# Operand preparation of stage 3 inside the last attention tiles: a home of its own, earlier transposes, scalings on another engine, other places for gates

### Which function is being tuned?

```python
x = x + 0.5 * ffn(layernorm(x));  x = x + attn(layernorm(x));  x = x + 0.5 * ffn(layernorm(x))

def ffn(x):                       # W_r, W_k, W_v: 1024 x 1024; x_prev is x shifted by one token
    xr = mu_r * x + (1 - mu_r) * x_prev
    xk = mu_k * x + (1 - mu_k) * x_prev
    return sigmoid(xr W_r) * (square(relu(xk W_k)) W_v)
# attn: 16 heads of 64, rope, window of 128 to both sides, softmax, output projection
```

### Which lines change?

- Semaphores `mixd_a`, `mixd_c`, `mulk`, `mulr` are added; the difference of `mix_d` raises `mixd_*`.
- The descriptor scratch of the software DMAs is halved to 8192 bytes a partition and every tensor moves down by 8192 bytes. In the room that this gives, `lnfc1` and `lnb` get addresses of their own behind all else.
- `tr_b` loads only the one column of tile 1 that is used, as a plain DMA of 128 x 8 elements of 2 bytes, in slot (4, 5). `tr("c", 2)` is issued in (5, 5) and `tr("c", 3)` in (6, 5), with no wait for the K weights. That wait is taken by DVE in `mix_d("c", 1)`, which now stands in (8, 4).
- The scalings of pairs 1, 2 and 3 go to ACT (`mul_k`, `mul_r`: eight ACTIVATEs each): both for pair 1 in (8, 5) ahead of the exponentials of that slot, for pairs 2 and 3 in (9, 5), (9, 6) and (10, 3), (10, 4) behind them. DVE keeps the additions (`add_k`, `add_r`): (8, 5) ahead of the maxima and (8, 6) for pair 1, (9, 6) and (10, 0) for pair 2, (10, 4) and (10, 5) for pair 3. `mix_d("c", 2)` goes from (9, 3) to (9, 2).
- The value units of pair 1, tile 0, go from (9, 6) to (9, 5) and the W unit of tile 15 from (9, 5) to (9, 6), its store one slot later. The four gates of pair 1 are spread: two in (9, 5) and two in (9, 7), in each slot one ahead of the maxima and one behind.

```diff
-BASE = 16512
+BASE = 8320
@@ b_units
-    elif s in (6, 7):
-        return [("vc", p - 8, s - 6, 0), ("vc", p - 8, s - 6, 1)]
+    elif s == 7 or s == (5 if p == 9 else 6):
+        return [("vc", p - 8, s // 7, 0), ("vc", p - 8, s // 7, 1)]
@@ build_nc
-    nc = bass.Bass("TRN2", target_bir_lowering=False)
+    nc = bass.Bass("TRN2", target_bir_lowering=False, dynamic_dma_scratch_size=8192)
-        ln_fm=[at("lnfc0", [128, 8, 272], F16, C0 + 35072), at("lnfc1", [128, 8, 272], F16, C0)],
+        ln_fm=[at("lnfc0", [128, 8, 272], F16, C0 + 35072), at("lnfc1", [128, 8, 272], F16, U0 + 98176)],
-    lnb = at("lnb", [128, 8, 128], F16, C0 + 12544)
+    lnb = at("lnb", [128, 8, 1], F16, U0 + 102528)
@@ sync_program
-            if st == "c" and p in (1, 2):
-                y.wait_ge(*full(("K", 8, 3) if p == 1 else ("Q", 8, 3)))
+            if st == "c" and p == 2:
+                y.wait_ge(*full(("Q", 8, 3)))
-            y.wait_ge(*full(("K", 8, 3)))
-            y.dma_start(lnb[:, :, :], ln3_d[128:256, :], transpose=True).then_inc(S["tlb"], 16)
+            y.dma_start(lnb[:, :, :], AP(ln3_d.tensor, 255 * DM, [[1, 128], [128, 8], [1, 1]]),
+                        allow_slow_non_contiguous=True).then_inc(S["tlb"], 16)
-                if s == 6 and 1 <= 2 * p - 3 <= 17:
+                if s == (7 if p == 9 else 6) and 1 <= 2 * p - 3 <= 17:
                     store_x2(2 * p - 3)
-                if p == 8 and s == 3:
+                if (p, s) == (4, 5):
                     tr_b()
+                if (p, s) == (5, 5):
                     tr("c", 2)
+                if (p, s) == (6, 5):
                     tr("c", 3)
@@ scalar_program
+        def mul_k(p):
+            B = bufs["c"]
+            xr, xk = B["xr"][place("c", p)], B["xk"][place("c", p)]
+            a.wait_ge(S["mixd_c"], p)
+            if turns("c", p):
+                a.wait_ge(*full(("kc", p - 2, 3)))
+            for c in range(8):
+                last = a.activation(xk[:, c, :], xr[:, c, :], AF.Copy, scale=mu[:, 8 + c:9 + c])
+            last.then_inc(S["mulk"], 1)
+
+        def mul_r(p):
+            xr = bufs["c"]["xr"][place("c", p)]
+            a.wait_ge(S["mulk"], p)
+            for c in range(8):
+                last = a.activation(xr[:, c, :], xr[:, c, :], AF.Copy, scale=mu[:, c:c + 1])
+            last.then_inc(S["mulr"], 1)
+                if (p, s) == (8, 5):
+                    mul_k(1)
+                    mul_r(1)
                 if group(p, s):
                     exps(*group(p, s))
+                if (p, s) in ((9, 5), (10, 3)):
+                    mul_k(p - 7)
+                if (p, s) in ((9, 6), (10, 4)):
+                    mul_r(p - 7)
@@ vector_program
+            elif st == "c" and p == 1:
+                v.wait_ge(*full(("K", 8, 3)))
+        def add_k(p):
+            B = bufs["c"]
+            xk = B["xk"][place("c", p)]
+            v.wait_ge(S["mulk"], p)
+            v.tensor_tensor(xk[:, :, :], xk[:, :, :], B["ln_fm"][place("c", p)][:, :, 16:272], ALU.add
+                            ).then_inc(S["mixk_c"], 1)
+                if (p, s) == (8, 5):
+                    add_k(1)
+                if (p, s) == (9, 5):
+                    gate("c", 1, 0, 0)
+                if (p, s) == (9, 7):
+                    gate("c", 1, 1, 0)
                 if group(p, s):
                     maxima(*group(p, s))
-                if (p, s) == (8, 3):
+                if (p, s) == (8, 4):
                     mix_d("c", 1)
                 if (p, s) == (8, 6):
-                    mix_k("c", 1)
-                if (p, s) == (9, 1):
-                    mix_r("c", 1)
-                if (p, s) == (9, 3):
+                    add_r(1)
+                if (p, s) == (9, 2):
                     mix_d("c", 2)
                 if (p, s) == (9, 5):
-                    mix_k("c", 2)
-                if (p, s) in ((9, 6), (9, 7)):
-                    gates("c", 1, s - 6)
+                    gate("c", 1, 0, 1)
+                if (p, s) == (9, 6):
+                    add_k(2)
+                if (p, s) == (9, 7):
+                    gate("c", 1, 1, 1)
```

More of the change, by code:

```diff
@@ L214, in build_nc @@
     pb = [psum[:, i, :] for i in range(8)]
-    names = ["small", "mus", "late", "gcos", "gwr0", "gwr1", "gwv0", "gwv1", "gwo",
+    names = ["small", "mixd_a", "mixd_c", "mulk", "mulr", "mus", "late", "gcos", "gwr0", "gwr1", "gwv0", "gwv1", "gwo",
              "dve", "pool", "const", "vones", "bias",
@@ L837, in mix_d @@
                 v.wait_ge(S["tlb"], 16)
-                step(v.tensor_scalar(prev, AP(lnb, 127, [[1024, 128], [128, 8], [1, 1]]), bsel[:, 0:1], None, ALU.mult))
+                step(v.tensor_scalar(prev, lnb[:, :, :], bsel[:, 0:1], None, ALU.mult))
             else:
@@ L850, in mix_d @@
                 v.wait_ge(*full(("Q", 8, 3)))
+            elif st == "c" and p == 1:
+                v.wait_ge(*full(("K", 8, 3)))
             v.wait_ge(S["dve"], own[0])
-            step(v.tensor_tensor(xr[:, :, :], lf[:, :, 16:272], lf[:, :, 15:271], ALU.subtract))
-            v.wait_ge(S["dve"], own[0])
+            v.tensor_tensor(xr[:, :, :], lf[:, :, 16:272], lf[:, :, 15:271], ALU.subtract).then_inc(S[f"mixd_{st}"], 1)
+            v.wait_ge(S[f"mixd_{st}"], pidx(st, p) + 1)
         def mix_k(st, p):
@@ L873, in mix_r, with add_r @@
             v.tensor_tensor(xr[:, :, :], xr[:, :, :], lf[:, :, 16:272], ALU.add).then_inc(S[f"mixr_{st}"], 1)
+        def add_k(p):
[4 more added lines that the diff above has]
+                            ).then_inc(S["mixk_c"], 1)
+        def add_r(p):
+            B = bufs["c"]
+            xr = B["xr"][place("c", p)]
+            v.wait_ge(S["mulr"], p)
+            v.tensor_tensor(xr[:, :, :], xr[:, :, :], B["ln_fm"][place("c", p)][:, :, 16:272], ALU.add
+                            ).then_inc(S["mixr_c"], 1)
         def square(st, p, u):
@@ L1077, in vector_program @@
                 if (p, s) == (10, 4):
-                    mix_k("c", 3)
+                    add_k(3)
                 if (p, s) == (10, 5):
-                    mix_r("c", 3)
+                    add_r(3)
                 if (p, s) == (10, 6):
```

2 lines of the change are left out of this document (1 added, 1 removed).

### What does the profiler show before the change?

How to read it: one execution, slowest core, us unless ns; L and a number is a source line. 1 busy time by engine, 2 the same in 40 slices (tenths; PEclk the granted TensorE clock), 3 DMA queues, 4 the chain that set the end, 5 groups by cost and what they waited for, 6 DMA issues and landing times.

```text
span 759.4 us, 17777 instructions; the slowest of 8 cores (749.3 to 759.4 us)
## 1 busy us (share of the span) xinstructions
PE 693.5 (91%) x5586; PEld 424.9 (56%) x5586; DVE 567.9 (75%) x1162; ACT 375.8 (49%) x691; POOL 299.7 (39%) x360
## 2 busy tenths in 40 slices
PE   1899999999999889999999999995696899999997
PEld 0674556666667566566656565653442545666653
DVE  3883978899945478888888887775787767677863
ACT  3543265545445566676767667662463213332131
POOL 4410232313210295979898989692700001111000
PEclk9999999999999999999999999997899999999999
DMA  9999789996941379999889999887698864432422
GB/s 202 172 176 166 190 213 235 213 188 131 186 151 43 55 121 162 188 183 188 177 190 168 203 172 184 166 167 130 121 188 160 193 152 139 139 94 109 132 55 84
DMA packets 207498, 119.37 MB, mean 157 GB/s; under 512 B 175152, under 2 KB 190000, under 8 KB 207408
## 3 DMA queue, kind: packets, MB, share of 16 engines
q1 hardware_dynamic: 191392, 103.30, 61.7%
q0 software_dynamic: 16016, 14.94, 15.1%
HBM read 57.40 MB, written 32.77 MB: 119 GB/s over the span
## 4 chain that ended last, share of the span: by engine, by line
PE 61%; DVE 18%; issue 8%; DMA 6%; ACT 3%; SPq 1%; POOL 1%; DVEq 1%; ACTq 0%; POOLq 0%
PE psum L1162 12%; PE psum L1116 11%; PE psum L1128 10%; PE psum L1140 9%; PE psum L1174 7%; PE psum L1154 5%; PE psum L1223 3%; PE psum L1206 3%; DVE nmx L989 3%; DVE psum L885 3%; ACT P L703 2%; DMA atfm<-attm 2%; DVE xkc L861 2%; DVE xrc L870 1%; DVE bn L803 1%
## 5 line engine op out<-in xcount | busy, mean ns | idle before, releaser
L703 ACT ACTIVATE P<-psum,nmx 128x384 bf16<-128x384 f32 x272 | 135.7, 584 | 118.3 <-DVE nmx L989 113.9
L274 POOL TENSOR_SCALAR mv<-mv 128x1 f32<-128x1 f32 x53 | 15.2, 286 | 330.1 <-DVE mv L806 224.5
L989 DVE TENSOR_REDUCE nmx<-psum 128x2 f32<-128x768 f32 x136 | 123.4, 948 | 18.5 <-PE psum L1206 17.8
L340 POOL TENSOR_TENSOR rt<-raw,cosr 128x512 f16<-128x512 f16 x60 | 72.6, 1210 | 62.1 <-ACT raw L676 55.1
L998 DVE TENSOR_TENSOR P<-P,masks 128x1024 bf16<-128x1024 bf16 x68 | 62.6, 920 | 28.9 <-ACT P L703 28.6
L343 POOL TENSOR_TENSOR rt<-raw,sinr 128x512 f16<-128x512 f16 x60 | 77.6, 1294 | 0.0
L1116 PE MATMUL psum<-xka,wk 128*128 128x256 f16 x576 | 67.3, 279 | 5.9 <-DVE xka L864 5.9
L676 ACT ACTIVATE raw<-psum,qkb_sb 128x256 f16<-128x256 f32 (+1 forms) x144 | 58.6, 483 | 23.0 <-PE psum L1162 19.3
L1174 PE MATMUL psum<-wo,atfm 128*128 128x512 f16 x272 | 65.8, 386 | 3.1 <-DMA atfm<-attm 3.1
L1116 PE MATMUL psum<-xkc,wk 128*128 128x256 f16 x512 | 60.1, 279 | 8.6 <-DVE xkc L864 5.8
L1162 PE MATMUL psum<-l2f,wqk 128*128 128x256 f16 x576 | 66.5, 275 | 0.2 <-DMA l2f<-ln 0.2
(11 more groups left out here) (96 smaller groups left out, 1030.5 us busy)
## 6 DMA issues: line engine op xcount, KB each, us to landing
xa<-x SPq DMA_DIRECT2D x18, 512.0 KB, 10.4
x<-xa SPq DMA_DIRECT2D x17, 512.0 KB, 3.7
xp<-x SPq DMA_DIRECT2D x17, 512.0 KB, 5.3
x<-xp SPq DMA_DIRECT2D x17, 512.0 KB, 4.1
xc<-x SPq DMA_DIRECT2D x16, 512.0 KB, 4.8
...
```

What stands on the lines that cost most here:

```text
L340: g.tensor_tensor(AP(rt[0], ofs, tok(1)), AP(src, ofs, tok(1)), AP(cosr, 256 * tab + ofs, [[512, 128], [0, 2], [1, 128 * n]]), ALU.mult)
L703: a.activation(P[n % 2][:, 384 * j:384 * (j + 1)], pb[j][:, 0:384], AF.Exp, bias=nmx[:, i:i + 1]).then_inc(S[f"ev{j}"], 1)
L989: v.tensor_reduce(nmx[:, 4 * (n % 2) + 2 * b:4 * (n % 2) + 2 * b + 2], AP(psum, 1024 * b, [[4096, 128], [512, 2], [1, 384]]), AX.X, ALU.ma ...
```

### How fast was the old version?

| | |
|---|---|
| time before, median of 3 runs | 759.47 us (759.12 to 760.66) |
| profiled execution: its time / span of its slowest core | 761.08 us / 759.4 us |
| spans of the 8 cores | 749.3 to 759.4 us |
| busy: PE, DVE, ACT, POOL | 693.5, 567.9, 375.8, 299.7 us |
| PE busy from 420 to 505 us | 84.19 of 85 us |
| PE busy from 505 to 605 us | 75.5 of 100 us |

### What was predicted before the run?

PE bounds the kernel, with holes and clock falls from 510 to 600 us on core 0. Gone 34.2 us, new 13.9, net 20.3 off the median 759.47: forecast 739.1 us, range 732 to 748.

### Did it help?

The kernel now needs 1.5% less time.

| | before | after |
|---|---|---|
| median time | 759.30 us (759.02 to 760.66, 4 runs) | 747.76 us (746.33 to 749.85, 4 runs) |
| ratio | | 0.985 [0.983, 0.987] |
| profiled execution: time / span of its slowest core | 761.08 / 759.4 us (core 0) | 747.95 / 746.4 us (core 2) |
| span of core 0 | 759.4 us | 736.4 us |
| mean of the 8 spans, profiled execution | 752.8 us | 740.2 us |

What follows compares the result with a forecast made beforehand.

Steps and rivals of the forecast that it cites:

- Pair 1 prepared early: Ahead of scores (8, 5), 8.35 us and 2.9 of clock go; new 5.0 hole ahead of (8, 6), plus 2.3 clock.
- Second hole: Ahead of the first `kc` unit: 5.84 us and 2.25 of clock go; the 1.32 ahead of `rc` goes too.
- W(15) later, and PT: Ahead of W(15), 2.49 us and 1.5 of clock go; late PT leaves a new 2.0 ahead of scores (9, 5).
- Gates: Around (9, 7) to W(16): new waits of 1.1, 0.2 and 1.8, 3.1 us instead of 4.13 + 1.6 + 2.20.
- Pair 7: At the end, DVE's stage 3 loop starts 1.65 us earlier, taking 1.0 of the 1.74 us hole.
- Scratch: Halved descriptor scratch: bounds 0 and 5 us, taken as 0.
- Early DMAs: Column load and two transposes in (4, 5) to (6, 5), behind each slot's PT: cost put at 0.5 us.
- The step that failed: Last step of the sum: core 0's net 20.3 us, subtracted from the median of 759.47, gives 739.1.
- Rival 1: DMA waits on PT and output transposes in stage 3 take the holes' place: 748 us, chance 0.17.
- Rival 2: Only the first hole is mended; ACT's 16 scalings run on and `kc` is late again: 748 us, chance 0.06.
- rival 3: Better: `mix_d` not held by POOL, clock holds, PT lands in time: 733 us, chance 0.14.
- Rival 4: Slower than before: DMAs in (4, 5) to (6, 5) push PT, 20.7 us in all: 759.5 us, chance 0.05.

Runs made afterwards that it cites:

- e1: Kernel before with only the smaller scratch, own addresses for `lnfc1` and `lnb`, three early DMAs and `mix_d` in (8, 4): 756.4 us, ratio 0.993.
- e3: Changed kernel with the loads of x for tiles 4 and 5 moved from (9, 2) to (10, 1): 750.48 us, ratio 0.987.
- f2: Changed kernel with pair 1's scalings in small pieces, `add_r` in (9, 1), and pair 3's transposes moved from (9, 6) to (9, 7): 742.1 to 745.3 us.
- e8: Kernel before with only the descriptor scratch halved and all tensors moved down: 759.84 us, ratio 0.999.
- f0: Changed kernel run again, unaltered, on a third chip: 744.0 and 748.3 us.
- the control: Kernel before run again, unchanged, as an experiment: 760.1 us, ratio 0.998.

### Why was the prediction right, and where it was wrong?

**Pair 1 prepared early: right, and partly by two errors that cancel.** Both old holes and their clock went. The new hole was priced at 4.8 and rounded to 5.0; it is 4.70 to 4.73 on all eight cores. The links hold too: `mix_d` ended 4.7 us behind the scores of (8, 4) where 5.3 were put, the scalings took 6.7 where 6.1 were put, and the two errors of 0.6 cancel. By the Trainium skill (ScalarE: Activation LUTs, What ACT_TABLE_LOAD costs) the spacing was an estimate of 0.40 us, against 0.37 from my row; eight ACTIVATEs took 3.30 us, which is seven times 0.40 and 0.49 for the last. The trace agrees with it. The clock behind cost 1.75 and the slower scores and product 0.6 on core 0: 2.4, put at 2.3 (on core 2 it cost 2.9).

**Second hole, `rc`: right.** `add_k` took 1.23 us, both first units run without a wait. e1 shows that this part is a cause of its own.

**W(15) later, and PT: right in kind, of a size that no single core tells.** 2.0 us were put ahead of (9, 5). Core 0 has 0.34, core 2 has 4.15, two cores have none and the others 0.35 to 2.58. The rows had said less than was read from them: the 0.7 us of core 6 before stands a slot later, ahead of (9, 6), and core 2 had 0.90 ahead of (9, 5). The cause I named, an issue of 5.6 us behind two loads, is shown by e3.

**Gates: the sum right, the releasers wrong.** 3.1 us were put; core 0 has 1.14 + 0.70 + 1.10 = 2.94. The 1.8 ahead of W(16) was to be a gate of DVE. It was `atfm`, 1.1 to 2.0 us on each core, issued behind the two transposes of pair 3, and f2 shows it. The 0.2 of a `kc` unit is in truth 0.70 ahead of a weighted product, released by DVE's normalise. That the sum is met on core 0 is luck. I had counted what SP issues earlier, and not what PE's earlier arrival finds in SP's queue. And the clock fell behind it (3.17 us for 1.89, and 0.25 and 0.23 in the next two groups), 1.8 us for which 1.0 had been set aside.

**Pair 7: wrong, small.** 1.0 of 1.74 us was to go; 1.54 is left on core 0. That DVE starts its last loop 1.65 us earlier does not carry to its end; why, no run shows.

**Scratch: right.** 0 was put, and nothing shows of it (e8).

**Early DMAs: undersized.** 0.5 us was put, with PT as what they might push. They cost 1.6 us on the mean core after, 2 us and more in some of the other kernels, and what they push is the transpose of `l2f` that SP issues behind them, which a K projection waits for two slots on. Holes at p 4 to 6 were named as a sign of being wrong, and they are there.

**The step that failed** is the last of the sum: "Net 20.3 off the span of core 0, which has all the holes of the others and the longest". Core 0 lost 23.0 us. The time is that of the slowest of eight cores, and which core that is was not the same in any two of the four runs after (cores 2, 5, 3, 4). The holes are of two kinds. Some are alike on all cores, run after run: `rc` 1.32, 4.71 after (f0 has one core at 5.71), and within a microsecond or so the gates' waits. Others hang on when a DMA lands and fall anew on each core: the first hole (5.5 to 8.35 before), W(15) (0 to 2.49), (9, 5) after (0 to 4.15). Core 0 had the longest of the first two in the execution profiled: 25.5 us of holes (24.9 in the prediction, which leaves out 0.63 ahead of W(17)), where the mean core had 21.9. (It had not the longest of every kind, as the prediction says: the second hole is 5.84 on core 0 and up to 6.43 elsewhere.) A sum over that core takes its excess off as well, and puts none on the core that ends last next time. Whether the excess is luck stays open: core 0 has the most holes in the control (24.0) and in e8 (22.9) too, yet it was the slowest in only 2 of 28 other runs of the kernel before.

On the mean core the holes fell by 12.0 us and the stretch from (8, 4) to (9, 7) by 15.5, from 75.5 to 60.0. Its span fell by 12.6 only. 1.9 us were lost again from (2, 0) to (8, 0): 221.7 us before, 223.6 after. The control took 223.0 and e8 222.6 there, so the early DMAs are one part of it and chance the other. 1.0 more was lost behind (9, 7), 167.4 us against 166.4, the stretch in which W(16) waits and the clock falls. Over the runs the mean of cores fell by 13.4. The 11.5 of the slowest core is less than either; on the first two chips of the experiments the kernel before had medians of 761.9 and 761.5 us, and not 759.3, which would make it 14.

**The rivals.** Rival 1, the DMA waits in place of the holes, at 748 us and with a chance of 0.17, is what the slowest core shows: 4.15 us with a fall of the clock ahead of (9, 5), then 1.69 and 1.56 ahead of W(16) and W(17). That its 748 meets the 747.8 is partly luck, as it was reckoned from core 0 at 759.4, and core 2 stood at 751.1 before. On the other cores it is weaker. For a time that is the longest of eight its price belonged into the forecast: f0's worst core has 3.04 at the same place. Rival 2 is out (`kc` is in time on all cores), rival 3 too (the clock fell). Rival 4 is out as a whole, since the kernel is faster, but its holes at p 4 to 6 are there, 1.6 us in all where it had 20.7.

By the Trainium skill (DMA: Bandwidth & Descriptors, Rules for kernel authors) a last dimension that is not contiguous gives one descriptor for each element, which spoke against the column load. It took SP 0.83 us to issue and landed 3.2 us after its issue on core 2, and nobody waited for it; but slot (4, 7), two behind it, takes 4.8 us on the mean core after and 4.4 to 4.6 in the four kernels without it. No run here tells whether a contiguous load would have cost less.
